# The adapter product B1 in three F32R passes instead of one F32 product

**Profile.** One profiled execution on the slowest core, in us unless ns is written; L12 is line 12 of the kernel. 1 busy time (PEld: TensorE's weight loads), 2 busy tenths in 40 slices (PEclk: granted clock), 3 DMA queues, 4 the chain that ended last, 5 costly groups with the idle time before them and its releaser, 6 DMA issues. The chain is left out here.

```text
span 387.8 us, 6233 instructions; the slowest of 8 cores (376.9 to 387.8 us)
## 1 busy us (share of the span) xinstructions
PE 320.6 (83%) x2235; PEld 221.3 (57%) x2235; DVE 289.8 (75%) x538; ACT 219.0 (56%) x348; POOL 185.8 (48%) x242
## 2 busy tenths in 40 slices
PE   0599999799999979999999656748689878868875
PEld 0466777587777767877775220236466655663322
DVE  0978895494486765999987776646999989957782
ACT  1655545565554644655554032078799998961751
POOL 2654873544452525656643100088776665616210
PEclk9999999999999989999999895569999999989969
DMA  6989503324566622272200049958969795100001
GB/s 130 343 276 305 170 0 111 108 76 133 146 176 177 177 69 68 72 241 68 70 0 0 2 128 271 276 205 263 384 203 309 222 354 227 56 2 0 0 3 54
DMA packets 17187, 56.94 MB, mean 147 GB/s; under 512 B 2306, under 2 KB 3074, under 8 KB 14084
## 3 DMA queue, kind: packets, MB, share of 16 engines
q1 hardware_dynamic: 16864, 56.01, 46.1%
q10 hardware_dynamic: 292, 0.53, 0.6%
HBM read 55.88 MB, written 0.66 MB: 146 GB/s over the span
## 5 line engine op out<-in xcount | busy, mean ns | idle before, releaser
L1260 DVE CUSTOM_DVE_ANT_0 d_scores<-d_ps,key_scales_bcast 128x1024 f32<-128x1024 f32 x64 | 75.8, 1217 | 17.0 <-DMA key_scales_bcast<-s_skT 7.6
L305 POOL TENSOR_TENSOR f_ffn_low<-f_ffn,f_w_high 128x512 fp32r<-128x512 f32 x32 | 48.9, 1527 | 65.4 <-ACT f_w_high L466 65.4
L1231 ACT ACTIVATE d_steps<-d_scores,d_bias,query_scales 128x2048 uint16<-128x2048 f32 x32 | 67.2, 2099 | 20.7 <-POOL d_bias L1211 20.7
L1313 PE MATMUL d_ps<-key_stepsT,query_stepsT 128*128 128x512 bf16 x128 | 44.3, 436 | 16.5 <-DVE d_max L1260 13.8
L1333 PE MATMUL d_pp<-identb,d_steps 128*128 128x128 bf16 x512 | 38.5, 230 | 11.2 <-ACT d_steps L1231 7.1
L1333 PEld LDWEIGHTS d_pp<-identb,d_steps 128*128 128x128 bf16 x512 | 31.9, 103 | 14.3 <-ACT d_steps L1231 8.2
L305 POOL TENSOR_TENSOR f_ctx_split_v<-ctxT,f_ctx_split_v 128x512 fp32r<-128x512 f32 x16 | 22.5, 1407 | 19.4 <-ACT f_ctx_split_v L466 19.3
L1343 PEld LDWEIGHTS d_po<-value_steps,d_stepsT 128*128 128x128 f16 x512 | 21.0, 97 | 14.8 <-DVE d_stepsT L1284 3.5
L1210 POOL TENSOR_SCALAR d_minus_largest<-d_max,d_minus_sq 128x1 f32<-128x1 f32 x32 | 11.9, 372 | 35.0 <-DVE d_max L1260 34.1
L603 ACT ACTIVATE f_gelu<-f_ph,f_bias 128x256 f32<-128x256 f32 x16 | 7.6, 473 | 34.6 <-PE f_ph L972 34.6
L881 PE MATMUL f_kp<-f_wk_low_high,f_ctx_split 128*128 128x512 f32 x64 | 26.9, 421 | 0.0
(11 more groups left out here) (273 smaller groups left out, 811.9 us busy)
## 6 DMA issues: line engine op xcount, KB each, us to landing
key_scales_bcast<-s_skT SPq DMA_DIRECT2D x16, 1024.0 KB, 12.0
f_ffn<-in_ffn SPq DMA_DIRECT2D x16, 640.0 KB, 5.3
values_and_weights<-in_w1T SPq DMA_DIRECT2D x8, 512.0 KB, 5.7
values_and_weights<-in_w2T SPq DMA_DIRECT2D x8, 512.0 KB, 7.5
d_w<-in_w1T SPq DMA_DIRECT2D x4, 1024.0 KB, 14.9
d_w<-in_w2T SPq DMA_DIRECT2D x4, 1024.0 KB, 9.6
ctxT<-in_ctxT SPq DMA_DIRECT2D x3, 1024.0 KB, 14.2
ctxT<-in_ctxT SPq DMA_DIRECT2D x4, 256.0 KB, 8.9
```

The source lines that it names most:

```text
L305: return eng.tensor_tensor(out.bitcast(F32R), x, y, ALU.subtract)
L1231: act.activation(PI[:, j, :], S[:, j, :], ACT.Exp, bias=nb[:, w, j:j + 1], scale=c["sq"][:, w % QT, HG * (w // QT) + j:HG * (w // QT) + j ...
L1260: dve.tensor_tensor_reduce(S[:, j, h * HALF:(h + 1) * HALF], PS[:, u % 2, :], SK[:, head % RING, h * HALF:(h + 1) * HALF], 1.0, -3.0e38, A ...
L1313: last = pe.matmul(PS[:, h, q * 512:(q + 1) * 512], Q[:, w % QT, w // QT, j, :], K[:, w // QT, at:at + 512], start=True, stop=True)
```

**Old kernel.**

- time, median of 3 runs: 391.4 us (390.03 to 391.54)
- profiled execution: time, span of the slowest core: 389.5 us, 387.8 us
- spans of the 8 cores: 376.9 to 387.8 us
- busy over the span: PE, DVE, ACT, POOL: 83%, 75%, 56%, 48%
- GpSimd's idle time ended by `f_w_high`, 62 to 206 us: 65.4 us in 29 waits
- `f_ph` product passes held up by `f_ffn_low`, whole span: 5.0 us in 3 waits

**Task.**

```python
probs = softmax(x @ Wr + br); w, idx = top_k(probs, 2)
base_h1 = x @ W1 + b1                              # 512 -> 2048
t1 = einsum('td,erd->ter', x, A1)
l1 = einsum('ter,efr->tef', t1, B1) * SCALING      # adapter product B1
a = gelu_new(base_h1[:, None, :] + l1)
mix = (a * combine[:, :, None]).sum(axis=1)
out = mix @ W2 + combine.sum(-1, keepdims=True) * b2 + l2
```

**Change tried.** B1 is taken into the split: the high part `W1H` and the low part `W1L` now have five blocks of 128 columns, the fifth being B1's. `TA` is split once, ahead of the loop, into high and low parts in a new tile `TAS`, and `adapter` is three F32R passes. The masks `MK` move into the memory of the GELU's tile, `TAS` takes memory that the query tile uses later, so GpSimd clears that tile only after the last adapter product. The release of `W1H`'s buffers moves from the end of `w1` to the end of the second adapter product.

```diff
-        MK = m.sb("f_mask", [P, 2, QT, P], BF16)
+        TAS = c["t_split"]
+        MK = GE[:, 0, :, :] ... .bitcast(BF16) ...
-        W1H = m.sb("f_w1_high", [P, 2, KB, P])
+        W1H = m.sb("f_w1_high", [P, 2, KB + 1, P])
-        W1B = lambda f: blocks(raw(f)[:, 0:KB * P], P)
-        B1B = lambda f: raw(f)[:, KB * P:(KB + 1) * P]
+        W1B = lambda f: blocks(raw(f)[:, 0:(KB + 1) * P], P)
-        W1L = lambda f: blocks(LOW[:, f % RF, 0:KB * P], P)
+        W1L = lambda f: blocks(LOW[:, f % RF, 0:(KB + 1) * P], P)
...
                 pool.wait_ge(vr_s, len(CHUNKS_OF_V))
+                pool.wait_ge(h_s, 2 * FB)
                 pool.memset(qz.bitcast(F32), 0.0).then_inc(qz_s, 1)
...
                     if f >= 2:
-                        act.wait_ge(w1_s, f - 1)
+                        act.wait_ge(h_s, 2 * (f - 2) + 2)
                     high(W1H[:, f % 2, :, :], W1B(f)).then_inc(w1h_s, 1)
...
-                dve.scalar_tensor_tensor(TA[:, 0, :], ..., MT[:, 0, :], ...).then_inc(t_s, 1)
+                st.then(dve.scalar_tensor_tensor(TA[:, 0, :], ..., MT[:, 0, :], ...))
+                st.then(dve.tensor_copy(TAS[:, 0, 0, :].bitcast(F32R), TA[:, 0, :]))
+                minus(dve, TAS[:, 1, 0, :], TA[:, 0, :], TAS[:, 0, 0, :]).then_inc(t_s, 1)
...
-                dve.tensor_tensor(TA[:, 1, :], TA[:, 1, :], TA[:, 0, :], ALU.subtract).then_inc(t_s, 1)
+                st.then(dve.tensor_tensor(TA[:, 1, :], TA[:, 1, :], TA[:, 0, :], ALU.subtract))
+                st.then(dve.tensor_copy(TAS[:, 0, 1, :].bitcast(F32R), TA[:, 1, :]))
+                minus(dve, TAS[:, 1, 1, :], TA[:, 1, :], TAS[:, 0, 1, :]).then_inc(t_s, 1)
...
                 def adapter(f, k):
                     pe.wait_ge(t_s, k + 1)
-                    pe.matmul(PH[:, f % 2, 0:TQ], B1B(f), TA[:, k, :], start=False, stop=True, ...).then_inc(h_s, 1)
+                    left = (W1H[:, f % 2, KB, :], W1L(f)[:, KB, :])
+                    for n, (i, h) in enumerate(((0, 0), (1, 0), (0, 1))):
+                        last = pe.matmul(PH[:, f % 2, 0:TQ], left[i].bitcast(F32R), TAS[:, h, k, :].bitcast(F32R), start=False, stop=(n == 2),
+                                         skip_group_check=(k == 1))
+                    last.then_inc(h_s, 1)
```

More of the change, by code:

```diff
@@ L189, in build_front @@
         TA = m.sb("f_t", [P, 2, TQ])
+        TAS = c["t_split"]
         GE = m.sb("f_gelu", [P, 2, 2, TQ])
+        MK = GE[:, 0, :, :].rearrange("p a t -> p (a t)").bitcast(BF16)[:, 0:2 * TQ].rearrange("p (k j n) -> p k j n", k=2, j=QT)
         MIX = m.sb("f_mix", [P, TQ])
@@ L257, in build_front @@
         of_act = lambda step: (of_act_s, ONCE_BY_ACT.index(step) + 1)
-        w1h_s, w1l_s, w1_s, w2h_s, w2l_s = (S(k) for k in ("w1_high", "w1_low", "w1_used", "w2_high", "w2_low"))
+        w1h_s, w1l_s, w2h_s, w2l_s = (S(k) for k in ("w1_high", "w1_low", "w2_high", "w2_low"))
         h_s, g_s, mx_s, mh_s, ml_s, t2_s, down_s = (S(k) for k in (
@@ L788, in _ @@
                 st.settle()
-                dve.scalar_tensor_tensor(TA[:, 0, :], KTR[:, 0:TQ], LORA_SCALE, MT[:, 0, :], ALU.mult, ALU.mult).then_inc(t_s, 1)
+                st.then(dve.scalar_tensor_tensor(TA[:, 0, :], KTR[:, 0:TQ], LORA_SCALE, MT[:, 0, :], ALU.mult, ALU.mult))
+                st.then(dve.tensor_copy(TAS[:, 0, 0, :].bitcast(F32R), TA[:, 0, :]))
+                minus(dve, TAS[:, 1, 0, :], TA[:, 0, :], TAS[:, 0, 0, :]).then_inc(t_s, 1)
                 st.did(dve.scalar_tensor_tensor(TA[:, 1, :], KTR[:, 0:TQ], LORA_SCALE, MT[:, 1, :], ALU.mult, ALU.mult))
@@ L793, in _ @@
                 st.settle()
-                dve.wait_ge(t_s, 1)
-                dve.tensor_tensor(TA[:, 1, :], TA[:, 1, :], TA[:, 0, :], ALU.subtract).then_inc(t_s, 1)
+                st.then(dve.tensor_tensor(TA[:, 1, :], TA[:, 1, :], TA[:, 0, :], ALU.subtract))
+                st.then(dve.tensor_copy(TAS[:, 0, 1, :].bitcast(F32R), TA[:, 1, :]))
+                minus(dve, TAS[:, 1, 1, :], TA[:, 1, :], TAS[:, 0, 1, :]).then_inc(t_s, 1)
                 def mixed(f):
@@ L966, in w1 @@
                     for k in range(KB):
-                        last = product(PH[:, f % 2, 0:TQ], parts(k), zT(k), k == 0, False)
-                    last.then_inc(w1_s, 1)
+                        product(PH[:, f % 2, 0:TQ], parts(k), zT(k), k == 0, False)
                 def adapter(f, k):
                     pe.wait_ge(t_s, k + 1)
-                    pe.matmul(PH[:, f % 2, 0:TQ], B1B(f), TA[:, k, :], start=False, stop=True, skip_group_check=(k == 1)).then_inc(h_s, 1)
+                    left = (W1H[:, f % 2, KB, :], W1L(f)[:, KB, :])
[3 more added lines that the diff above has]
+                    last.then_inc(h_s, 1)
                 def down(f):
@@ L1666, in build_program @@
              "kT": m.sb("key_stepsT", [P, G, T], BF16), "v": m.sb("value_steps", [P, TT, D], BF16),
-             "qz": m.sb("query_stepsT", [P, QT, G, HG, P], BF16)}
+             }
+        with ExitStack() as early:
+            c["t_split"] = Memory(nc, early).sb("adapter_split", [P, 2, 2, TQ])
+        c["qz"] = m.sb("query_stepsT", [P, QT, G, HG, P], BF16)
         c["ctx"] = m.sb("ctxT", [P, TT, KB, P])
```

**Effect.** The kernel now needs 0.88% more time.

| | before | after |
|---|---|---|
| time, median of 4 runs | 391.39 us (390.03 to 391.54) | 393.81 us (392.74 to 394.67) |
| ratio of the comparison, 95% interval | | 1.0088 (1.0053 to 1.0123) |
| profiled execution: time, span of the slowest core | 389.5, 387.8 us | 392.74, 391.0 us |

The account below looks back on a forecast made before the run. Two paths side by side, TensorE's queue and the freeing of the f+2 weights (GELU, cast, low part), bound each turn with almost no slack. 391.4 + 3.5 + 0.3 + 0.9 - 0.5 = 395.6 us, between 392.8 and 398.0.

Parts of the forecast that it names:

- 0.07 us for each adapter product: TensorE's adapter: 0.43 us becomes three passes taking 0.36, saving 0.07 on each of 32 products, some 2.2 us.
- ten turns at 0.35 us each: Loop turns up to f = 9: W1 parts come about 0.37 us later, so ten turns by 0.35 lose 3.5 us.
- the low part was taken to grow by 0.33 us: GpSimd's W1 subtraction: 512 to 640 columns adds 0.33 us to 1.48, below the proportional 1.85.
- the slack was put at nothing: Between low part's end (105.42) and W1's pass (105.47): almost no slack, likewise in turns up to f = 9.
- The split ahead of the loop: Before the first adapter: two more dependent VectorE operations, each like one of 0.42 us, with waits 0.9 us.
- Turns 10 and 11: Loop turns 10 and 11: more slack than earlier turns, so they lose only 0.3 us together.
- The end: Last turns of the loop: they give back about 0.5 us.
- The way to the other side: Wider cast and subtraction cost next to nothing; 2.2 us saved less 0.9 at start: 390.1 us; faster by over 0.5%: 0.07.

**Why the prediction was right in its mechanism and too large in its price.**

The forecast was 395.6 us (392.8 to 398.0), with a chance of 0.79 that the kernel is slower by over 0.5%. Measured were 393.81 us, 2.4 above the kernel before where 4.2 had been forecast: the direction and the cause came as forecast, the price was little more than half of it.

**The cause.** TensorE did not lack work: it waited for W1's low part. In every turn f the W1 block of turn f + 2 is cast by ScalarE behind the second GELU and then subtracted by GpSimd, and TensorE, when nothing holds it, comes to the first pass of W1's product about 3.2 us after the second adapter product started. Before the change the low part came just in time in most turns, with 0.08 us to spare. Taking B1 into the same cast and subtraction made them 640 columns wide instead of 512, and the W1 product waited. With B1's cast and subtraction put apart, at the end of the turn, and everything else of the change kept, the kernel took 390.79 us against 390.59 of the kernel before: the loss was gone. With the wide cast and subtraction alone, the adapter again one F32 product, it took 394.13 us in the same comparison: the loss was there.

**What the three passes save.** The forecast had 0.07 us for each adapter product, from three passes 0.12 us apart against 0.43 for the F32 product. That they save something is shown: the way from the second adapter product to the second pass of W1's product, on which two adapter products lie, was 3.37 us with B1's parts apart instead of 3.53 before. In the changed kernel it was 3.65, so that the saving of 0.16 was eaten by a wait of 0.28.

**The step that failed: ten turns at 0.35 us each.** The forecast let each turn up to f = 9 lose 0.35 us. The turns 0 to 9 and the stretch to the tenth lost 0.96 + 0.35 = 1.3 us together, not 3.5; in the turns with a values product it was about 0.1 each (11.08 instead of 10.99 us on most cores). Two terms were mis-sized. First, the low part was taken to grow by 0.33 us and grew by 0.17, from 1.48 to 1.65. Where no VectorE operation with two inputs in SBUF had begun ahead of it, the subtraction took 1.29 us for 512 columns and 1.55 for 640, so the wider one costs 0.26. The 1.48 held another 0.19 us, beside VectorE's second mix operation, with 0.33 us of overlap. The longer cast let the subtraction start later, the overlap fell to 0.22 us, and the 1.65 holds only 0.10 of it. Second, the slack was put at nothing and was 0.08 us: W1's second pass came 0.36 us behind the end of the low part before and 0.28 where TensorE waits. So 0.11 for the cast and 0.17 for the low part, less 0.08 for the adapter and 0.08 of slack, is 0.12 a turn, as the way from the adapter to W1's second pass shows (3.53 to 3.65). The same working fits the kernel with the wide parts alone, where the adapter saves nothing: 0.11 + 0.17 - 0.08 = 0.20, measured 0.19 (3.72).

**A path the forecast did not have.** From turn 9 to 10 the changed kernel lost 0.35 us. That this is also the forecast's price of a turn is luck, as it came another way. There VectorE's second mix operation falls into GpSimd's subtraction. On one core of the kernel before and the same core of the changed kernel, in the timeline:

```profile
159.78 1.39 POOL L305 TENSOR_TENSOR f_ffn_low<-f_ffn,f_w_high 128x512 fp32r<-128x512 f32 x1 [1.80 <-ACT f_w_high L466]
160.06 1.39 DVE L805 TENSOR_TENSOR f_mix<-f_mix,f_gelu 128x256 f32<-128x256 f32 x1
161.48 0.41 ACT L466 CAST f_mix_split<-f_mix 128x256 fp32r<-128x256 f32 x1 [1.78 <-DVE f_mix L805]
```

```profile
159.01 1.72 POOL L305 TENSOR_TENSOR f_ffn_low<-f_ffn,f_w_high 128x640 fp32r<-128x640 f32 x1 [1.75 <-ACT f_w_high L467]
159.35 1.67 DVE L808 TENSOR_TENSOR f_mix<-f_mix,f_gelu 128x256 f32<-128x256 f32 x1
161.05 0.41 ACT L467 CAST f_mix_split<-f_mix 128x256 fp32r<-128x256 f32 x1 [2.11 <-DVE f_mix L808]
...
162.97 0.37 PE L1073 MATMUL f_ktr<-weight_sums,ones 128*128 128x16 f32 x2 [0.50 <-ACT key_stepsT L515]
```

An operation of 0.42 us takes 1.39 us, then 1.67: in both it ends 0.28 to 0.29 us behind the end of the subtraction. ScalarE's cast of the mix waits for it, and ScalarE's copy of the transposed keys, for which a product of turn 10 waits, stands behind that cast in ScalarE's queue. The Trainium skill ("SBUF — State Buffer", section "Who interferes with whom") states that a VectorE operation with two inputs in SBUF and a GpSimd operation that reads SBUF exclude each other, whichever issues first going through whole; the trace agrees, with 1.67 us for an operation of 0.42. The other two kernels measured fit this. On the same core the product of turn 10 that waits for the copy started 4.68 us behind the second GELU of turn 9 before, 5.12 in the changed kernel and 5.03 with the wide parts alone. With B1's parts apart it was 5.26: there VectorE's first mix operation falls into the subtraction and takes 1.51 us, and ScalarE's separate cast of B1 stands ahead of the copy. That this path makes the whole of the 0.35 was read from the traces and not tried.

**The other terms.** The split ahead of the loop was put at 0.9 us; the way from the copy of the masks to the second GELU of turn 0 grew by 0.60 (9.73 to 10.33), and not at all in the kernel without the split (9.74). The first adapter pass came 0.78 us later behind that copy (1.02 to 1.80), less than 0.9 as the cast took 0.29 us instead of 0.42; the rest came back behind it, where the two adapter products of turn 0 became shorter by about 0.08 each. Turns 10 and 11 were put at 0.3 together and lost 0.31. The end was to give back 0.5 and gave 0.12. The sum by the trace is 2.10 of the 2.4 us.

**The way to the other side**, that the wide operations cost next to nothing, did not come: the cast grew by 0.11 us (0.61 to 0.72) and the subtraction, free of VectorE, by 0.26 (1.29 to 1.55).

**What to carry to other kernels.**

When two chains meet at one instruction, measure the slack between them before work is moved from one to the other: here 0.08 us of slack decided that work taken off TensorE came back as its wait. Compare with a case that is known to wait, since the 0.05 us from the end of the one operation to the start of the other was there with and without a wait. A small operand that is needed late should not ride in the operation that feeds a product needed early: apart, the same work cost none of this wait, though the kernel was not measurably faster than before the change: 0.6 us went into the set-up ahead of the loop and 0.5 into a later wait. And a duration measured beside another engine's operation is not one to scale by columns: the 1.48 us of the subtraction were 1.29 of work and 0.19 of standing in line.

**What the runs showed of the hardware.**

At a granted clock of 2.4 GHz three F32R passes of 256 columns took 0.35 us, as starts 0.117 us apart, where the one F32 product took 0.43: on TensorE the change itself is worth less than 0.1 us a product.

GpSimd's subtraction, where no VectorE operation with two inputs in SBUF had begun ahead of it, took 0.46 us for 128 columns (with B1's parts apart), 1.29 for 512 and 1.55 for 640; ScalarE's cast took 0.29, 0.61 and 0.72. Neither grows in proportion, and a line through the first two points leaves a fixed part of about 0.2 us in each, by estimate. The rows of the subtraction for 512 and 640 columns, core 0 of the kernel before and of the changed kernel:

```profile
169.80 1.29 POOL L305 TENSOR_TENSOR f_ffn_low<-f_ffn,f_w_high 128x512 fp32r<-128x512 f32 x1 [2.23 <-ACT f_w_high L466]
```

```profile
169.13 1.55 POOL L305 TENSOR_TENSOR f_ffn_low<-f_ffn,f_w_high 128x640 fp32r<-128x640 f32 x1 [2.30 <-ACT f_w_high L467]
```

GpSimd and VectorE hold each other up either way round. A VectorE operation that began 0.3 us into the subtraction ended 0.28 to 0.29 us behind it; a subtraction that began 0.33 us before the end of such an operation took 0.19 us longer, and one that began 0.22 before it 0.10 longer.
